# A transformer block with rebuilt modulation and q/k stacking, half of the stacking transfers issued by GpSimd

### What is the reference?

```python
mod = jax.nn.swish(c) @ w_mod + b_mod
sh_msa, sc_msa, g_msa, sh_mlp, sc_mlp, g_mlp = jnp.split(mod, 6, axis=1)
xn = _ln(x) * (1 + sc_msa[:, None, :]) + sh_msa[:, None, :]
qkv = xn @ w_qkv + b_qkv                  # then split into 16 heads of 18
q, k = _ln(q, g_q), _ln(k, g_k)
attn = jax.nn.softmax(jnp.einsum('bhqd,bhkd->bhqk', q, k) * HD ** (-0.5), axis=-1)
o = jnp.einsum('bhqk,bhkd->bhqd', attn, v)
x = x + g_msa[:, None, :] * (o @ w_proj + b_proj)
xn2 = _ln(x) * (1 + sc_mlp[:, None, :]) + sh_mlp[:, None, :]
h = jax.nn.gelu(xn2 @ w1 + b1, approximate=True)
x = x + g_mlp[:, None, :] * (h @ w2 + b2)
```

### What was edited?

- The modulation is applied before the transposes: shift and scale rows are made once for all sequences, stored to DRAM and loaded again as rows broadcast to 128 partitions. The bias of the second MLP product becomes a row too.
- q and k are transposed as float32 in blocks of 6 heads (12 transposes a sequence), split into high and low in `qk_parts`, and put into the stacked layout `qkT` by 24 transfers between places of SBUF a sequence: 12 of 108 KB issued by SyncE, 12 of 54 KB issued by GpSimd.
- q, k, v are computed two sequences ahead, in halves of 432 columns; GpSimd no longer does any part of the q/k norm.
- Weights are laid out on the host so that each needs two loads.

```diff
+BLOCK_HEADS = 6
+BLOCKS = 3
+STACK_DMAS = 2 * BLOCK_HEADS
+STACKED = 16 * STACK_DMAS
...
+        def stack_rows(engine, s_done, r, slot, part, count):
+            slots = qkT[:, :, :, :].bitcast(F32).rearrange("p c u n -> p (c u) n")
+            parts = qk_parts[:, :, :, :].bitcast(F32).rearrange("p a b n -> p (a b) n")
+            for h in range(BLOCK_HEADS):
+                at, first = HALF * (h % 2) + HD * r, slot + h // 2
+                engine.dma_start(slots[at:at + HD, first:first + BLOCKS * (count - 1) + 1:BLOCKS, :],
+                                 parts[HD * h:HD * (h + 1), part * BLOCKS:part * BLOCKS + count, :]).then_inc(s_done, 16)
...
+            def stack(n):
+                sp.wait_ge(s_qkl, BLOCKS * n + BLOCKS)
+                sp.wait_ge(s_score, UNITS * n)
+                for r, slot, part, count in ((1, 0, Q_LO, 2 * BLOCKS), (2, 0, Q_HI, 2 * BLOCKS)):
+                    stack_rows(sp, s_stk, r, slot, part, count)
...
+            def stack_high(n):
+                pool.wait_ge(s_score, UNITS * n)
+                pool.wait_ge(s_qkh, BLOCKS * n + BLOCKS)
+                for slot, part in ((0, Q_HI), (SLOTS, K_HI)):
+                    stack_rows(pool, s_stkh, 0, slot, part, BLOCKS)
+            for p in range(SEQS):
+                if p + 3 < SEQS:
+                    ln_power(0, p + 3)
                 ln_power(1, p)
+                if p + 1 < SEQS:
+                    stack_high(p + 1)
...
         # TensorE
+            for p in range(SEQS):
+                pe.wait_ge(s_stk, STACKED * (p + 1))
+                pe.wait_ge(s_stkh, STACKED * (p + 1))
...
+                scores(p, 0)
+                scores(p, 1)
+                if older:
+                    down(p - 2, MU - 1)
+                scores(p, 2)
+                values(p, 0)
...
+                project(p, 0)
+                project(p, 1)
+                if mlp:
+                    down(m, 0)
+                if more:
+                    qk_transpose(p + 1, 0)
+                if p + 3 < SEQS:
+                    ln_transpose(0, p + 3)
+                if mlp:
+                    up(m, 2)
+                if more:
+                    qk_transpose(p + 1, 1)
+                if mlp:
+                    down(m, 1)
+                if more:
+                    pe.wait_ge(s_qkl, BLOCKS * (p + 1) + 1)
+                    qk_transpose(p + 1, 2)
+                if mlp:
+                    up(m, 3)
+                    down(m, 2)
...
+                ln_transpose(1, p)
+                if mlp:
+                    up(m, 4)
+                    down(m, 3)
...
         # ScalarE, end of a pass
+                if mlp:
+                    gelu(m, 3)
+                if more:
+                    qk_high(p + 1, 2)
+                ln_high(1, p)
+                if mlp:
+                    gelu(m, 4)
...
         # VectorE, end of a pass
+                add_gated_b2(p)
+                if mlp:
+                    split_hidden(m, 3)
+                if more:
+                    qk_low(p + 1, 2)
+                ln_low(1, p)
+                if mlp:
+                    split_hidden(m, 4)
```

More of the change, by code:

```diff
@@ L78, in dit_block @@
         w_hi = sb("w_hi", [P, 2, W_ALL], F32R)
+        with nc.sbuf_tensor("raw_main", [P, 2, W_ALL], F32) as raw_main:
+            pass
         w_lo = sb("w_lo", [P, 2, W_ALL], F32R)
@@ L126, in dit_block @@
-        kT = sb("kT", [P, UNITS, SEQ], F32R)
-        v_ext = sb("v_ext", [P, TILES, NH, VW])
+        with nc.sbuf_tensor("raw_mod", [KM + 1, 3, NMOD], F32) as raw_mod:
+            pass
+        hidden = sb("hidden", [P, 2, 2 * SEQ])
         hid_hi = sb("hid_hi", [P, 2, 2 * SEQ], F32R)
         hid_lo = sb("hid_lo", [P, 2, 2 * SEQ], F32R)
+        x2 = [sb(f"x2_{i}", [P, TILES, H]) for i in range(2)]
+        x_res = sb("x_res", [P, TILES, H])
+        y = sb("y", [P, TILES, H])
+        with nc.sbuf_tensor("raw_tail", [STACK, W_ALL], F32) as raw_tail:
+            pass
@@ new lines, in dit_block @@
+        attn = sb("attn", [P, GROUPS, SEQ])
+        o_norm = sb("o_norm", [P, TILES, H])
+        o_hi = sb("o_hi", [P, 2, SEQ], F32R)
+        o_lo = sb("o_lo", [P, 2, SEQ], F32R)
+        with nc.sbuf_tensor("mod_rows", [SEQS, ROWS, H], F32) as mod_rows:
+            pass
+        prob = sb("prob", [P, 4, 4 * SEQ])
+        o_tail = sb("o_tail", [STACK, SEQ], F32R)
+        x_ln = [sb(f"x_ln_{i}", [P, TILES, H]) for i in range(2)]
+        both = ("qkv", "mlp")
+        z = [sb(f"z_{n}", [P, TILES, H]) for n in both]
@@ L187, in dit_block @@
[L187 to L192, removed]
+            return 6 if u == 1 else 2 if u % 2 == 0 else 0
@@ L227, in dit_block @@
         block = ctx.enter_context(nc.Block())
[L229 to L246, removed]
+        weight_cols = {"qkv": slice(W_QKV, W_QKV + 3 * H), "proj": slice(W_PROJ, W_PROJ + H), "w1": slice(W_1, W_1 + MLP)}
@@ L382, in _ @@
-            pool.wait_ge(s_gain, 1)
-            for t in range(TILES):
-                qk_gain(0, t)
-            ln_power(0, 1)
-            def body(p, further, more, prev, older):
-                if more:
-                    copy_mod(0, p + 1)
-                    qk_gain(p + 1, 0)
-                    qk_rsqrt(p + 1)
-                    qk_gain(p + 1, 1)
-                if further:
-                    ln_power(0, p + 2)
+            for v in v_ext:
+                nc.gpsimd.memset(v[:, :, :, HD + 1:VW], 0.0)
+                last = nc.gpsimd.memset(v[:, :, :, HD:HD + 1], 1.0)
@@ new lines, in _ @@
+            last.then_inc(s_vz, 1)
+            for c in range(2):
+                last = nc.gpsimd.memset(qkT[:, c, :, :].bitcast(F32), float(c))
+            last.then_inc(s_qkz, 1)
+            pool.wait_ge(s_qkz, 1)
+            nc.gpsimd.memset(qk_parts[HALF:BROWS, :, BLOCKS - 1, :].bitcast(F32), 0.0).then_inc(s_qkz, 1)
+            def ln_power(which, n):
+                pool.wait_ge(s_var[which], n + 1)
+                nc.gpsimd.tensor_tensor(ln_rstd[which][:, :], ln_var[which][:, :], minus_half[:, :],
+                                        ALU.pow).then_inc(s_rstd[which], 1)
@@ new lines, in _ @@
+            pool.wait_ge(s_const, 1)
+            pool.wait_ge(s_qkz, 2)
+            def stack_high(n):
[3 more added lines that the diff above has]
+                    stack_rows(pool, s_stkh, 0, slot, part, BLOCKS)
+            for n in range(3):
+                ln_power(0, n)
+                if n == 1:
+                    stack_high(0)
+            for p in range(SEQS):
+                if p + 3 < SEQS:
+                    ln_power(0, p + 3)
@@ L426, in ln_transpose @@
+            def ln_transpose(which, n):
                 pe.wait_ge(s_z[which], n + 1)
-                rows = P if j < 2 else TAIL3
                 for t in range(TILES):
-                    last = nc.tensor.transpose(psum[0:rows, ln_bank(which, n)[j], t * P:(t + 1) * P],
-                                               z[:, t, j * P:j * P + rows], ident[:, :])
+                    for j in range(2):
+                        nc.tensor.transpose(psum[:, 2, j * SEQ + t * P:j * SEQ + (t + 1) * P],
+                                            z[which][:, t, j * P:(j + 1) * P], ident[:, :])
+                    last = nc.tensor.transpose(psum[0:TAIL, 3, t * P:(t + 1) * P], z[which][:, t, 2 * P:H], ident[:, :])
@@ new lines, in qkv, with qk_transpose @@
+                last = dense(dst, lambda k: xs_hi[0][0][:, k, tok], lambda k: xs_lo[0][0][:, k, tok],
+                             xs_tail[0][0][:, tok], slice(half * HALF_QKV, (half + 1) * HALF_QKV), False)
+                if half == 1:
+                    last.then_inc(s_qkv, 1)
+            def qk_transpose(n, i):
+                if i == 0:
+                    pe.wait_ge(s_qkn, n + 1)
+                parts = ((0, 0), (0, 1)) if i == 0 else ((1, 0), (1, 1)) if i == 1 else ((0, 2), (1, 2))
+                for at, (c, b) in enumerate(parts):
+                    rows = LAST_ROWS if b == BLOCKS - 1 else BROWS
+                    for t in range(TILES):
+                        col = c * H + b * BROWS
+                        last = nc.tensor.transpose(psum[0:rows, 6 + i % 2, at * SEQ + t * P:at * SEQ + (t + 1) * P],
+                                                   qk_norm[n % 2][:, t, col:col + rows], ident[:, :])
+                last.then_inc(s_qkT, 1)
@@ L467, in scores @@
+            def scores(p, u):
+                if u >= 2 and u != 3:
                     pe.wait_ge(s_exp, UNITS * p + u - 1)
@@ new lines, in attn_transpose, with o_transpose @@
+                    pe.wait_ge(s_exp, UNITS * p + UNITS)
+                for g in range(GROUPS):
+                    last = nc.tensor.transpose(psum[:, t, g * P:(g + 1) * P], attn[:, g, t * P:(t + 1) * P], ident[:, :])
+                last.then_inc(s_oT, 1)
+            def o_transpose(p, t):
+                pe.wait_ge(s_on, TILES * p + t + 1)
+                for k in range(2):
```

(257 more changed lines are left out.)

1134 lines of the change are left out of this document (429 added, 705 removed).

### Where does the old version spend its time?

The page is one execution under the profiler, slowest core; times in us unless marked ns, Lnnn a source line. Parts: engine busy times, 40 slices in busy tenths (PEclk is TensorE's granted clock), DMA queues, the critical chain, the costliest instruction groups (busy, mean ns, idle before and its releaser), DMA issues.

```text
span 360.6 us, 7676 instructions
## 1 busy us (share of the span) xinstructions
PE 319.3 (89%) x2796; PEld 281.1 (78%) x2796; DVE 275.6 (76%) x776; ACT 200.9 (56%) x326; POOL 72.6 (20%) x156
## 2 busy tenths in 40 slices
PE   0889169936999999999999999999999999879895
PEld 0878055735699969995999599959996999469895
DVE  7796985677888798879888988898889877546522
ACT  1056238334656765677567747674768476824331
POOL 1026010062007100710072007200720071000000
PEclk9999757985999999999999999999999999998999
DMA  6990002000200120013001300030101010100010
GB/s 171 268 343 21 2 5 79 4 0 22 80 1 3 51 84 3 1 36 99 2 0 31 104 2 1 16 120 2 49 2 52 2 50 2 52 0 2 2 49 33
DMA packets 12522, 16.61 MB, mean 46 GB/s; under 512 B 1489, under 2 KB 11189, under 8 KB 12482
## 3 DMA queue, kind: packets, MB, share of 16 engines
q1 hardware_dynamic: 12482, 16.08, 15.3%
HBM read 13.69 MB, written 2.38 MB: 45 GB/s over the span
## 4 chain that ended last, share of the span: by engine, by line
PE 74%; DVE 8%; issue 6%; SPq 5%; DMA 2%; ACT 2%; POOL 2%; DVEq 0%; ACTq 0%; POOLq 0%
PE psum L245 31%; PE psum L528 16%; PE psum L485 9%; PE psum L472 7%; PE psum L453 5%; PE psum L429 3%; SPq L273 2%; DMA gate<-in_b 2%; PE psum L643 2%; PE psum L498 2%; SPq L265 1%; DVE qk_sum L927 1%; PE psum L524 1%; ACT arena L759 1%; DVE kT L982 1%
## 5 line engine op out<-in xcount | busy, mean ns | idle before, releaser
L759 ACT ACTIVATE arena<-psum 128x1024 f32<-128x1024 f32 x64 | 61.7, 1025 | 8.6 <-PE psum L472 8.1
L366 POOL TENSOR_TENSOR arena<-arena,gain 128x288 f32<-128x288 f32 x16 | 12.2, 760 | 190.1 <-DVE arena L963 190.1
L774 ACT ACTIVATE arena<-psum 128x512 f32<-128x512 f32 (+1 forms) x40 | 22.1, 553 | 49.3 <-PE psum L245 49.1
L1037 DVE TENSOR_TENSOR hid_lo<-arena,hid_hi 128x512 fp32r<-128x512 f32 (+1 forms) x40 | 25.7, 644 | 27.8 <-ACT hid_hi L774 27.8
L453 PE MATMUL psum<-ident_r,qk_stack 128*128 128x128 f32 x256 | 29.8, 264 | 17.6 <-DVE qk_stack L974 11.7
L528 PE MATMUL psum<-w_hi,hid_hi 128*128 128x288 f32 x144 | 44.5, 309 | 0.0
L453 PEld LDWEIGHTS psum<-ident_r,qk_stack 128*128 128x128 f32 x256 | 27.1, 150 | 19.9 <-ACT gate_rows L797 8.1
L528 PE MATMUL psum<-w_lo,hid_hi 128*128 128x288 f32 x144 | 42.5, 295 | 0.0
L528 PE MATMUL psum<-w_hi,hid_lo 128*128 128x288 f32 x144 | 42.4, 295 | 0.0
L485 PE MATMUL psum<-arena,v_ext 128*32 128x256 f32 x512 | 34.9, 391 | 0.4 <-ACT arena L759 0.3
L245 PE MATMUL psum<-xs_hi_mlp,w_hi 128*128 128x256 f32 x144 | 29.6, 287 | 1.6 <-DVE xs_tail_mlp L913 1.6
(11 more groups left out here) (142 smaller groups left out, 794.5 us busy)
## 6 DMA issues: line engine op xcount, KB each, us to landing
x_ln<-in_x SPq DMA_DIRECT2D x8, 288.0 KB, 3.6
arena<-in_x SPq DMA_DIRECT2D x8, 288.0 KB, 3.2
out<-arena SPq DMA_DIRECT2D x8, 288.0 KB, 2.2
arena<-in_w_mod SPq DMA_DIRECT2D x1, 1296.0 KB, 12.2
arena<-in_w SPq DMA_DIRECT2D x1, 1296.0 KB
arena<-in_w SPq DMA_DIRECT2D x1, 1152.0 KB
arena<-gate_scratch SPq DMA_DIRECT2D x8, 144.0 KB, 3.5
gate<-gate_scratch SPq DMA_DIRECT2D x8, 144.0 KB, 3.2
```

The costliest lines, as they stand in the source:

```text
L366: nc.gpsimd.tensor_tensor(q_gained[:, t, :].rearrange("p (h d) -> p h d", d=HD), qk_norm[:, t, 0:H].rearrange("p (h d) -> p h d", d=HD), g ...
L759: nc.scalar.activation(prob[:, u % 4, :].rearrange("p (c n) -> p c n", c=2), psum[:, score_bank(u):score_bank(u) + 2, :], ACT.Exp).then_in ...
L774: last = nc.scalar.activation(dst[:, i % 2, 0:n], psum[:, hidden_bank[i % 2], 0:n], ACT.Gelu_apprx_tanh)
L1037: nc.vector.tensor_tensor(hid_lo[:, i % 2, 0:n], hidden[:, i % 2, 0:n], hid_hi[:, i % 2, 0:n], ALU.subtract).then_inc(s_hs, 1)
```

### How long did it take before?

| | before |
|---|---|
| time, median of 3 | 362.7 us (362.12 to 366.64) |
| profiled execution | 362.46 us, span 360.6 us |
| PE / DVE / ACT / POOL busy | 319.3 / 275.6 / 200.9 / 72.6 us |
| chain that ended last | PE 74%, DVE 8%, issue 6%, SPq 5% |
| granted TensorE clock, mean | 0.957 |

### Did it help?

Change in run time: +49.9%.

| | before | after |
|---|---|---|
| time, median | 362.42 us (4 runs) | 545.25 us (542.53 to 545.48, 4 runs) |
| ratio | | 1.499, 95% interval 1.487 to 1.511 |
| profiled span | 360.6 us | 543.5 us |
| start to first scores | 53.1 us | 140.4 us |
| first to last scores | 259.4 us | 360.7 us |

The account below looks back on a forecast made before the run. The prediction took the steady part as bound by TensorE at full clock. Savings alone gave about 343 us; eight stacking waits added 48, making 391 us; allowing for slower transfers, issues and clock it took 396 us, range 358 to 436.

Parts of the forecast that it names:

- term for set-up and end: At both ends of the kernel: fewer small set-up loads and no exposed last layer norm save perhaps 8 us more.
- term for the waits before the scores: Before each sequence's scores, TensorE waits for all the stacks, some 6 us; eight stacks cost 48 us.
- term for TensorE's work: In TensorE's chain, fewer transposes and two new bias products save some 1.7 us a sequence, 12 us in all.
- term for the issues: On SyncE, after the last q/k copy and subtractions: 12 stacking transfers at 1.46 us for 3, 5.8 us.
- chain of 11 us: From the fourth up product: GELU passes, copies and subtractions about 3 us, issues 5.8 us, last landing some 2.2 us later.
- 4.8 us of TensorE's work to cover it: Meanwhile TensorE has two down products (1.66 us), one up tile (0.83) and one transpose group (0.68): 4.8 us.
- The landing: The last of SyncE's 12 stacking transfers lands some 2.2 us after the issues.
- GpSimd's half: GpSimd's 12 issues had no price; if no dearer than SyncE's, they run beside the others.
- At most 4 us a sequence: Slower transfers or issues, and a clock that falls in the holes, can add 4 us a sequence.
- The 1.7 us a sequence: TensorE's saving from transposes, less two bias products of about 0.14 us each: some 1.7 us a sequence.
- 343 us: Whole kernel's time by the savings alone, some 12 us on TensorE and perhaps 8 us more, before the stacking waits.

### Why it came out slower than forecast

The direction was right, and for the reason given; the size was not: the forecast was 396 us, at most 436, and the kernel took 545. The slowdown comes from two waits of TensorE for transfers. With the 24 transfers a sequence that fill the stacked q and k left out after the first sequence the kernel took 448.3 us, 97 us less. With the modulation weights loaded as 96 partitions and one in place of 97 it took 475.6 us, 70 us less, which is still above the range. With both it took 379.1 us, so these two make 166 of the 183 us. The forecast was a sum that came to 391 us. Of the 154 us that it lacked, some 90 lie in its term for set-up and end, 50 in its term for the waits before the scores, with the clock that falls in them, and 15 in its term for TensorE's work.

**The set-up was mis-sized, and with the wrong sign.** The prediction counted loads, found fewer, and put the set-up and the end together at "perhaps 8 us more" of saving. The set-up became 87 us longer. Two loads of 97 partitions went through a single DMA engine (DMA share 0.06 of the 16, 26 GB/s), TensorE waited 80 us for them, and SyncE was held for 16.5 and 44.4 us in the issues behind them. Splitting 97 into 96 and 1 gave back 67 us of the start. The remaining 20 us were not taken apart. New on the way to the first scores are the store and reload of the modulation rows (14.1 and 3.9 us) and the filling of the first stack (11.6 us). By the trace most of the 14.1 us is not the store's own: it moves 18 KB behind weight loads that keep the DMA engines 79% busy, and a later one of 45 KB took 2.7 us. Only the end was as forecast: it is 6 us shorter.

**The hole before the scores was the right mechanism; its term for the issues was too small by half.** The prediction had a chain of 11 us behind the last product that the copies wait for, and 4.8 us of TensorE's work to cover it. In the sequence looked at, 3 us from that product to the last low part were foreseen and 2.8 measured, and the cover was 4.9 us. The landing was put at 2.2 us; it was 2.5 us there and 3.4 in the mean. But the 12 issues were priced from a load before, 0.49 us each, 5.8 us together; they took 10.2 to 11.9 us, 0.93 us each in the mean. With a third of the bytes, and the DMA engines 23% busy, they still took 0.83 us each, and so did the 24 transfers of 54 and 108 KB issued by SyncE alone. So the price belongs to the issue: 12 of them are 10 us, and the full bytes, with GpSimd's transfers beside them, add 1.1 us. With 16 partitions in place of 18 the 12 issues took 8.1 us and the wait was 2.5 us shorter. The wait was 12.8 us, seven times, and 4.0 us once, for eight times 6 forecast.

**GpSimd's half was left unpriced and turned out a help.** Its 12 issues took 7.2 us and ended 5 us before SyncE's. With all 24 on SyncE the kernel took 607.6 us. The split saves 62 us against that; it does not cause the loss.

**The clock was foreseen, and is the small part.** At most 4 us a sequence were allowed for slower transfers and the clock together. With the holes, TensorE was busy for 250.3 us between the first and the last scores, without them 235.5 for the same matmuls: 15 us, 2 us a sequence, at a granted clock of 0.83 and 0.95. Behind a hole, 6 products of the second MLP matrix took 1.74 us at a granted clock of 0.50, where 12 took 1.59 us at 1.00.

**The 1.7 us a sequence were saved on TensorE, but not in the time.** They were worked out from the transposes and products that go, as if the rest of TensorE's program stayed closed up. The first part held. With the stacking transfers left out, a full sequence (granted clock 1.00) kept TensorE busy for 34.7 us, where before it was 36.3. The second did not: TensorE now stands still for 2.0 us of it, 1.6 us of that waiting for the exponentials between scores and 0.4 us for the output's low parts before the projection, where before it was busy throughout. So a sequence took 36.7 us against 36.3. With both causes out the stretch from first to last scores is 262.4 us against 259.4: 3 us more, where 12 us less were forecast.

Without either cause the kernel took 379.1 us against 364.3, 4% more even with free transfers: 19 us more before the first scores, 3 us more between them, 6 us less at the end. The "343 us" that everything else was added to was never there, and that lies mostly in the set-up.

### What carries over to other kernels?

Before a transfer is counted as bytes, look at its partition count: 97 in place of 96 cost 67 us here, and one more transfer for the odd row cost under a microsecond of issue. A re-layout by many small transfers is priced by count x issue time on the queue that ends last, plus one landing, and compared with the work that the waiting engine has left; 12 x 0.83 us could not hide behind 4.9 us. On an engine that is 99% busy, work taken away counts only if the order that replaces it stays closed up: here 1.6 us less work met 2.0 us of new waits. Run the new order with the new transfers taken out before they are tuned, and look at the time to the first useful product by itself.

### What did the runs show of the hardware?

- The median issue by SyncE of a transfer between 18 partitions and 18 others took 0.787 us, whether 36, 54 or 108 KB; between 16 and 16 it took 0.603 us, and a load of x, 128 partitions and 288 KB, 0.45 us. The partition count matters, by itself or by the engines that it leaves; what else separates 0.60 from 0.45 was not tried. GpSimd's median issue took 0.599 us for 18 partitions and 54 KB, 0.505 us for 18 and 18 KB, and 0.510 us for 16 and 48 KB.
- Between 16 and 16 partitions all 16 DMA engines are busy (share 1.02, against 0.59 with 18), and yet only 206 GB/s are moved, against 159. What holds the engines then was not found; the few partitions at either end may do it, which was not tried.
- A load that runs on one engine holds up the issues behind it, however small: SyncE stood for 44.4 us in the issue of a 9 KB load. Large loads on many engines do it too, for less: in the kernel before, an issue behind all the weight loads took 8.9 us.
